# Where a group's value products stand among its logits, and what follows a group's last tile

## The chip, the cores and the metric

The kernel runs on one core of a Trainium2 chip, as one launch. The metric is the device time of one execution in microseconds (us). A core has TensorE (PE, matrix products), ScalarE (ACT), VectorE (DVE), GpSimd (POOL) and a queue that only issues transfers (SP). Each takes its own instructions in order and they meet at semaphores.

## The reference, cut to what matters

One layer: differential cross-attention of 64 queries over 6272 context rows (16 heads of width 8, each split into two halves of 4), then a small self-attention and a mixture of experts on 64 rows. The change lies in the cross-attention:

```
q1, q2 = q[..., :4], q[..., 4:];  k1, k2 = k[..., :4], k[..., 4:]
a1 = softmax(q1 k1^T / 2);  a2 = softmax(q2 k2^T / 2)        # 64 x 6272 for each head
out = ((a1 - lam * a2) v) * 0.8 ... @ out_proj
```

## The kernel before, in words

The 16 heads go in 8 **groups** of two heads. A group has 49 key tiles of 128 keys, taken in 13 **steps** p = 0 to 12 (`PAIRS`): twelve steps of four tiles and a last one of a single tile. Four kinds of PE work alternate:

- **Logits** (`logits`, L1071): one product of 64 contraction rows and 128 columns for a tile and a head. Head 0 uses the upper 64 rows of the array, head 1 the lower, so the two run side by side. A full step has eight. They fill one **ring entry** (a PSUM bank) for each head, entries e0 and e1 of the step; the ring has three (`RING`). An entry may be refilled when ACT has read it (`entry_free`, semaphore `ring_read`). The code issues two logits of e0 first (here: the **pair**), then, once e1 is free too, the other six (the **six**), which mark e0 full after four.
- **Exponentials** (L871): ACT reads an entry and writes 128x512 numbers to `probs`; two in a step, 128x128 in the last.
- **Value product** (`values`, L1087; here **V**): four tiles with all 128 contraction rows, fp32, onto one PSUM bank that sums over the group. It waits for both exponentials of its step. The last step's is small (L1094).
- **Unit** (`pass1`, L1042): 448 keys of *a later group's* raw logits, two products on both halves; DVE takes their maximum (L930). There are two buffers: a unit waits until the reduction two units back is done (`p1_empty`). 14 units make a group's maxima. When they are done DVE writes `negmax`, and PE makes the **max row** (`max_row`, L1056 and L1058), a ring entry from which ACT copies the group's scaled queries (L861). Without that copy no logit of that group can start.

When a group's 13 value products are done, ACT copies the sums out (`save_sums`, L877); the next group's first V waits for that copy. In the last group PE also makes the position-bias table (L1187) and seven products on the sums of the earlier groups (`sums`, L387).

All of this is one list written out by hand: PE's order is what the loop over g and p issues. Before, `ready` value products stand in each step between pair and six (in steps 0 and 12 behind the logits), the units stand at the end of the step, and the max row stands just ahead of step 12's logits. SP's loads of stacked keys (`kst`) for group 2 must land before its first unit, which is issued in step 10 of group 0. Units run ahead: those at the end of a group belong to the group after the next.

Of the kernel before, what the change touches and what calls it, by code (L numbers as in the profile page):

```python
# [15 lines left out]
T = 64  # L16
S = 6272
D = 128
H = 16
HD = D // H  # L20
SUB = HD // 2
GROUPS = H // 2
# [7 lines left out]
U = 2 * CHUNKS  # L30
# [20 lines left out]
PAIRS = 13  # L51
# [2 lines left out]
RING = 3  # L54
PROBS = 8
KBUF = 3
AHEAD = 4
LAG = 2
FIRST_VALUES = 4
SPLIT1 = 4 * CK  # L60
PER_SLOT = 2 * PAIRS + 1
LAST_E = PER_SLOT * GROUPS - 1
# [35 lines left out]
def perceiver_layer(nc, a_in, ctx_in, b_in, w1_in, w2_in, d_in, bias_scratch, kparts_dram, out):  # L98
    with ExitStack() as ctx:
# [103 lines left out]
        def d_(k, n):  # L203
            return wd[0:n, D_AT[k][0]:D_AT[k][1]]
# [120 lines left out]
        def entry(g, p, s):  # L325

            return PER_SLOT * g + 1 + 2 * p + s + (p == PAIRS - 1 and g < GROUPS - 1)

        def row_entry(g):

            return PER_SLOT * g - 2 if g else 0
# [9 lines left out]
        def bank(i):  # L341
            return p1[:, i // 2, i % 2, :] if i < 4 else ring[:, i - 4, :] if i < 7 else acc[:, :]
# [483 lines left out]
        @block.scalar  # L826
        def _(act):
            for c in range(2):
                load_context(act, c)
            act.wait_ge(table_in, 1)  # L830
            nc.scalar.activation(spare[:, :], spare[:, :], ACT.Exp)

            def save_values(t0, nt, src):

                dst = vall[:, t0:t0 + nt, :, :].rearrange("p t g (h v) -> p t (g h) v", v=VW)[:, :, :, 0:HD]
                nc.scalar.copy(dst, src.rearrange("p (t h v) -> p t h v", t=nt, v=HD)).then_inc(v_read, 1)  # L836

            act.wait_ge(wk_done, 2)
            for kind, u in ORDER:
                if kind in "kv":  # L840
                    i = UNITS.index((kind, u))
                    act.wait_ge(unit_full, i + 1)
                if kind == "k" and u % 2 == 0:
                    nc.scalar.activation(kparts[:, 0, UK * u:UK * u + UK], bank(UNIT_BANK[i])[:, 0:UK],  # L844
                                         ACT.Identity, bias=bk16[:, :]).then_inc(k_read, 1)
                elif kind == "k":
                    if u >= 4:
                        act.wait_ge(klo_odd, u // 2 - 1)
                    nc.scalar.activation(kf[:, u // 2 % 2, :], bank(UNIT_BANK[i])[:, 0:UK],  # L849
                                         ACT.Identity, bias=bk16[:, :]).then_inc(k_read, 1)  # L850
                elif kind == "v":
                    save_values(NT * u, NT, bank(UNIT_BANK[i]))
                elif (kind, u) == ("q", 1):
                    act.wait_ge(q_ps, 2)
                    act.wait_ge(qmask, 3)
                    nc.scalar.activation(qlow[:, 1:GROUPS, :], q_psum(1, GROUPS), ACT.Copy,
                                         scale=mlow16[:, 0:1]).then_inc(q_low, 1)

            def max_row(g):
                act.wait_ge(ring_full, row_entry(g) + 1)  # L860
                nc.scalar.copy(qmax[:, g % 2, :], ring[:, row_entry(g) % RING, 0:COLS]).then_inc(ring_read, 1)  # L861

            def exponents(g, p):
                q = PAIRS * g + p
                n = len(tiles_of(p))
                if q >= PROBS:
                    act.wait_ge(probs_free, q - PROBS + 1)
                for s in range(2):
                    e = entry(g, p, s)
                    act.wait_ge(ring_full, e + 1)  # L870
                    nc.scalar.activation(probs[:, q % PROBS, s, 0:n, :],  # L871
                                         ring[:, e % RING, 0:n * COLS].rearrange("p (i n) -> p i n", n=COLS),
                                         ACT.Exp, scale=SUB ** -0.5 / MSCALE).then_inc(ring_read, 1)

            def save_sums(g):
                act.wait_ge(probs_free, PAIRS * (g + 1))
                nc.scalar.copy(accs[:, g, :], acc[:, 0:2 * COLS]  # L877
                               ).then_inc(acc_saved, 1)

            max_row(0)  # L880
            for g in range(GROUPS):
                for p in range(PAIRS):
                    if p == PAIRS - 1 and g < GROUPS - 1:
                        max_row(g + 1)
                    exponents(g, p)
                    if g == 0 and p < len(LATE_V):
                        t0, nt = LATE_V[p]
                        act.wait_ge(unit_full, len(UNITS) + p + 1)
                        save_values(t0, nt, bank(7)[:, 0:nt * D])
                    if g > 0 and p == 1:  # L890
                        save_sums(g - 1)
                    if g == GROUPS - 1 and p == 5:
                        act.wait_ge(lam_s, 2)
                        nc.scalar.activation(lame[:, :], lamd[:, :], ACT.Exp).then_inc(lam_e, 1)
            save_sums(GROUPS - 1)
            tail_act(act)
# [99 lines left out]
        def _(pe):  # L996
# [64 lines left out]
            def entry_free(e):  # L1061

                if e >= RING:
                    pe.wait_ge(ring_read, e - RING + 1)
                else:
                    bank_read(pe, 4 + e % RING)
# [65 lines left out]
            max_row(0)  # L1132

            issued = 1 + max(u for k, u in ORDER if k == "m")
            waiting, used = [], 0
            for g in range(GROUPS):
                for p in range(PAIRS):
                    if g == 0:
                        ready = 0 if p < FIRST_VALUES else min(2, p - LAG + 1 - used)
                        target = issued + 1 + (p % 4 == 3)  # L1140
                    else:
                        ready = (1, 1, 0, 2)[p] if p < 4 else 1
                        target = U * (g + 1) + AHEAD + (p + 1) * U // PAIRS
                    if p == 0:
                        pe.wait_ge(ring_read, row_entry(g) + 1)
                    if p == PAIRS - 1:
                        if g < GROUPS - 1:
                            max_row(g + 1)
                        for s in range(2):
                            entry_free(entry(g, p, s))  # L1150
                            logits(g, p, s, 0).then_inc(ring_full, 1)
                    else:
                        entry_free(entry(g, p, 0))
                        for i in range(2):
                            logits(g, p, 0, i)
                    if p not in (0, PAIRS - 1):
                        for _ in range(ready):
                            values(*waiting.pop(0))
                            used += 1
                    if p < PAIRS - 1:  # L1160
                        entry_free(entry(g, p, 1))
                        for s, i in ((1, 0), (0, 2), (1, 1), (0, 3)):
                            last = logits(g, p, s, i)
                        last.then_inc(ring_full, 1)
                        for i in (2, 3):
                            last = logits(g, p, 1, i)
                        last.then_inc(ring_full, 1)
                    if p in (0, PAIRS - 1):
                        for _ in range(ready):
                            values(*waiting.pop(0))  # L1170
                            used += 1
                    waiting.append((g, p))
                    if g == 0 and p < len(LATE_V):
                        t0, nt = LATE_V[p]
                        if p > 0:
                            pe.wait_ge(v_read, V_BLOCKS + p)
                        else:
                            bank_read(pe, 7)
                        project_values(t0, nt, bank(7))
                    while issued < min(target, U * GROUPS):  # L1180
                        pass1(issued)
                        issued += 1
                    if g == GROUPS - 1:
                        if p == 4:
                            pe.wait_ge(p1_empty, U * GROUPS)
                            pe.wait_ge(d_in_s, 16)
                            pe.matmul(bank(1)[0:H, 0:2 * T - 1], d_("table", 32), d_("onehot", 32),  # L1187
                                      start=True, stop=True).then_inc(rel_ps, 1)
                            pe.wait_ge(b_in_s, 16)
                        if 5 <= p < 5 + GROUPS - 1:  # L1190
                            sums(pe, p - 5)
            while waiting:
                values(*waiting.pop(0))
            tail_pe(pe)
# [82 lines left out]
```

## Time and profile before

| | |
|---|---|
| median of 3 runs | 209.85 us (206.47 to 213.48) |
| profiled execution | 206.92 us, span 205.1 us |
| PE / DVE / ACT / POOL busy | 188.6 / 146.9 / 134.5 / 86.0 us |
| granted TensorE clock | 0.999 of 2.4 GHz over the span |
| groups of full rhythm | about 60 to 157 us |
| logits L1071 / value products L1087 / units L1042, PE busy | 62.3 / 58.3 / 45.3 us |

PE's busy time counts overlapping pipelined products, and their ends are modelled, so 92% does not mean that PE has no room. What to read instead are the starts: how long after one kind of work the next kind starts, and whose end released it.

### The profile page before, as it was taken

To read this page: it belongs to the slowest core of one execution; us is meant where nothing else is said; L and a number is where in the kernel's file an instruction comes from. 1 tells how busy PE (TensorE), PEld (TensorE's weight loads), DVE (VectorE), ACT (ScalarE), POOL (GpSimd) and SP (SyncE) were. 2 spreads that over 40 slices of the span, in tenths; PEclk is the share of its full clock that TensorE was granted. 3 is DMA by queue.
4 is the path that set the end of the run, shared out by engine and by line. 5 is a ranking of instruction groups with operands and counts; after the bars stand their busy time and mean duration, and the time that the engine had idled before them with its cause. 6 is when DMAs were issued, how large, how long until landed. Compare 5 with 4: busy or idle time off the path is not lost.

```text
span 205.1 us, 5762 instructions
## 1 busy us (share of the span) xinstructions
PE 188.6 (92%) x2468; PEld 99.4 (48%) x2468; DVE 146.9 (72%) x202; ACT 134.5 (66%) x272; POOL 86.0 (42%) x80
## 2 busy tenths in 40 slices
PE   7999999889889989999989999998997999887993
PEld 2254668644344434444434444444443466554882
DVE  5459788699898989989979979998980010355373
ACT  2265544767778968968977986996898867122330
POOL 6465568002099999878999990000000000101000
PEclk9999999999999999999999999999999999999999
DMA  6953139993993162253353004000000020000000
GB/s 198 415 152 55 28 51 100 222 415 105 378 274 114 17 245 54 80 151 138 102 136 127 3 3 157 3 0 3 0 3 5 2 54 0 0 3 2 3 3 6
DMA packets 6073, 19.53 MB, mean 95 GB/s; under 512 B 1952, under 2 KB 2720, under 8 KB 5664
## 3 DMA queue, kind: packets, MB, share of 16 engines
q1 hardware_dynamic: 4528, 13.79, 22.7%
q0 software_dynamic: 1232, 4.46, 7.3%
q10 hardware_dynamic: 288, 0.92, 1.5%
q8 instruction: 19, 0.31, 0.7%
q14 instruction: 6, 0.05, 0.1%
HBM read 14.31 MB, written 3.25 MB: 86 GB/s over the span
## 4 chain that ended last, share of the span: by engine, by line
PE 65%; DMA 10%; ACT 7%; issue 7%; DVE 5%; SPq 4%; POOL 1%; POOLq 0%; ACTq 0%; DVEq 0%
PE acc L1087 21%; PE ring L1071 16%; PE p L1042 9%; ACT probs L871 6%; DMA key_parts<-kparts 6%; PE ring L1002 5%; SPq L698 3%; DVE mx L930 3%; DMA wa<-a_in 2%; PE p L387 2%; DMA kst<-key_parts 2%; PE p L409 2%; PE ring L409 1%; PE p L1002 1%; PE acc L409 1%
## 5 line engine op out<-in xcount | busy, mean ns | idle before, releaser
L930 DVE TENSOR_REDUCE mx<-p 128x2 f32<-128x896 f32 x112 | 119.0, 1089 | 13.8 <-PE p L1042 10.8
L871 ACT ACTIVATE probs<-ring 128x512 f32<-128x512 f32 (+1 forms) x208 | 108.4, 574 | 25.6 <-PE ring L1071 22.3
L1071 PE MATMUL ring<-qmax,kst 64*128 64x128 f16 x784 | 62.3, 219 | 4.7 <-ACT probs L871 4.1
L1087 PE MATMUL acc<-probs,vall 128*18 128x256 f32 x768 | 58.3, 385 | 0.4
L1071 PEld LDWEIGHTS ring<-qmax,kst 64*128 64x128 f16 x784 | 34.1, 94 | 49.1 <-ACT probs L871 41.7
L1042 PE MATMUL p<-kst,qraw 64*128 64x448 f16 x224 | 45.3, 353 | 2.8 <-DVE mx L930 1.9
L569 POOL TENSOR_TENSOR rstd<-veps,power 64x1 f32<-64x1 f32 x3 | 1.7, 557 | 67.6 <-DVE veps L577 65.3
L797 POOL TENSOR_SCALAR ctxT<-ctxT 128x1024 f32<-128x1024 f32 (+1 forms) x9 | 23.6, 2623 | 7.1 <-DMA ctxT<-w_in 6.6
L1042 PEld LDWEIGHTS p<-kst,qraw 64*128 64x128 f16 x224 | 15.9, 93 | 15.3 <-issue 5.6
L1087 PEld LDWEIGHTS acc<-probs,vall 128*18 128x18 f32 x768 | 14.3, 96 | 11.1 <-issue 1.5
L789 POOL DMA_DIRECT2D ctxT<-w_in x9 | 5.6, 619 | 16.7 <-DMA key_parts<-kparts 14.6
L1002 PE MATMUL ring<-ctxT,wk 128*128 128x448 f32 x24 | 11.6, 578 | 0.0
L801 POOL TENSOR_TENSOR kparts<-ctxT,kparts 128x1024 f16<-128x1024 f32 (+1 forms) x5 | 9.7, 1939 | 0.4
L844 ACT ACTIVATE kparts<-ring,bk 128x448 f16<-128x448 f32 x6 | 3.8, 633 | 7.9 <-PE ring L1002 7.8
L801 POOL TENSOR_TENSOR ctxT<-ctxT 128x1024 f16<-128x1024 f32 x4 | 8.5, 2135 | 0.3
L586 DVE RECIPROCAL rec<-p 128x16 f32<-128x16 f32 x1 | 0.3, 258 | 11.0 <-PE p L387 11.0
L942 DVE SCALAR_TENSOR_TENSOR kparts<-ring,bk,kparts 128x448 f16<-128x448 f32 x6 | 4.1, 682 | 5.0 <-ACT kparts L844 5.0
L763 POOL CAST kparts<-accs 128x448 f16<-128x448 f32 x7 | 3.9, 563 | 8.6 <-ACT accs L849 8.6
L1011 PE MATMUL acc<-wa,ctxT 128*128 128x128 f32 x50 | 7.2, 285 | 0.3 <-ACT vall L836 0.3
L765 POOL TENSOR_TENSOR kparts<-accs,kparts 128x448 f16<-128x448 f32 x7 | 7.2, 1035 | 0.6
L1011 PEld LDWEIGHTS acc<-wa,ctxT 128*128 128x128 f32 x50 | 6.3, 191 | 1.9 <-issue 1.1
L1011 PE MATMUL ring<-wa,ctxT 128*128 128x128 f32 x48 | 6.8, 286 | 0.0
(198 smaller groups left out, 168.7 us busy)
## 6 DMA issues: line engine op xcount, KB each, us to landing
kst<-key_parts SPq DMA_DIRECT2D x12, 392.0 KB, 4.3
ctxT<-w_in POOLq DMA_DIRECT2D x8, 512.0 KB, 4.5
ctxT<-ctx_in SPq DMA_DIRECT2D x5, 448.0 KB, 7.4
key_parts<-kparts SPq DMA_DIRECT2D x1, 1792.0 KB, 11.1
key_parts<-kparts SPq DMA_DIRECT2D x1, 1344.0 KB, 12.6
ctxT<-ctx_in ACTq DMA_DIRECT2D x2, 448.0 KB, 5.0
kst<-kparts SPq DMA_DIRECT2D x14, 56.0 KB, 2.2
wb<-b_in SPq DMA_DIRECT2D x1, 614.5 KB, 10.2
```

The lines of the kernel that those rows point to most:

```text
L409: last = pe.matmul(out, w(wn), x(xn_), start=False, stop=True, skip_group_check=True)
L698: sp.dma_start(dst, src).then_inc(done, 16)
L765: nc.gpsimd.tensor_tensor(kparts[:, 1, k], kf[:, n % 2, :], kparts[:, 0, k], ALU.subtract).then_inc(klo_odd, 1)
L797: nc.gpsimd.tensor_scalar(w, w, WSCALE, None, ALU.mult).then_inc(w_scaled, 1)
L801: nc.gpsimd.tensor_tensor(part[:, 1, k0:k1], w, part[:, 0, k0:k1], ALU.subtract).then_inc(w_split, 1)
L871: nc.scalar.activation(probs[:, q % PROBS, s, 0:n, :], ring[:, e % RING, 0:n * COLS].rearrange("p (i n) -> p i n", n=COLS), ACT.Exp, scale ...
L930: nc.vector.tensor_reduce(mx[:, g % 2, :, u], p1[:, n % 2, :, 0:UK], AX.X, ALU.max).then_inc(p1_empty, 1)
L1002: pe.matmul(bank(UNIT_BANK[i])[:, 0:UK], wk16[:, :], ctxT[:, UK * u:UK * u + UK], start=True, stop=True).then_inc(unit_full, 1)
L1011: last = pe.matmul(dst[:, P * t:P * t + P], ctxT[:, k:k + P], a_("wv"), start=True, stop=True)
L1042: last = pe.matmul(p1[:, n % 2, s, 0:UK], qraw[tile(s), g, :], kst[tile(s), g % KBUF, UK * u:UK * u + UK], start=True, stop=True)
L1071: return pe.matmul(ring[:, entry(g, p, s) % RING, COLS * i:COLS * i + COLS], kst[tile(s), g % KBUF, P * t:P * t + P], qmax[tile(s), g % 2, :],
L1087: last = pe.matmul(sums_ps[row:row + 2 * VW, :, :], vall[:, t, g, :], probs[:, q % PROBS, :, i, :], start=(t < 4), stop=(t >= KT - 5), ski ...
```

## The change

The order of PE's work in the loop is rewritten; the instructions themselves and their numbers stay. (1) In groups 1 to 7 an even step from 2 on handles two value products, one between pair and six as before, one behind its unit; an odd step handles none, so its eight logits follow one another. Step 0 handles the two left from the group before, behind its unit. In group 0 all value products stand behind units. (2) At a group's end the order is max row, a unit, a value product, the two logits of step 12, a unit. Step 0 of the next group follows. Before, it was max row, two logits, a value product, two units. (3) ACT copies a group's sums after the next group's step 0 instead of step 1. (4) Units are dealt by a table (`UNITS_AT`), one in each step and one on each side of step 12, instead of by a target. In the last group the bias table and the sums come one step earlier, ahead of the value product.

```diff
-AHEAD = 4
-LAG = 2
-FIRST_VALUES = 4
+BETWEEN = range(2, PAIRS - 1, 2)
+FIRST_SUMS = 4
+UNITS_AT = ((1, 1, 1, 1, 1, 1, 2, 1, 1, 2, 1, 1), (1,) * 12, (0,) * 12)
+VALUES_AT = ((0, 0, 0, 0, 2, 2, 1, 1, 1, 1, 1, 0), (2, 0) + (1, 0) * 5, (2, 0) + (1, 0) * 5)
...
-                    if g > 0 and p == 1:
+                    if g > 0 and p == 0:
                         save_sums(g - 1)
...
+                for p in range(PAIRS - 1):
+                    entry_free(entry(g, p, 0))
+                    for i in range(2):
+                        logits(g, p, 0, i)
+                    if g > 0 and p in BETWEEN:
+                        next_values(1)
+                    entry_free(entry(g, p, 1))
...
                     waiting.append((g, p))
+                    units(UNITS_AT[kind][p])
...
+                    next_values(VALUES_AT[kind][p])
...
+                if g < GROUPS - 1:
+                    max_row(g + 1)
+                    units(1)
+                next_values(1)
+                for s in range(2):
+                    entry_free(entry(g, PAIRS - 1, s))
+                    logits(g, PAIRS - 1, s, 0).then_inc(ring_full, 1)
+                waiting.append((g, PAIRS - 1))
+                if g == 0:
+                    next_values(1)
+                units(1)
```

The two places where PE's order moves follow, as rows of the program (line, kind, out<-in by tile, size, count). `ring<-qmax,kst` are logits, `acc<-probs,vall` value products, `p<-kst,qraw` units. After the change the same code stands two lines lower.

PE, two steps in the middle of group 1, before:

```order
L1071 MATMUL ring<-qmax,kst 128x128 x2
L1087 MATMUL acc<-probs,vall 18x256 x4
L1071 MATMUL ring<-qmax,kst 128x128 x6
L1042 MATMUL p<-kst,qraw 128x448 x2
L1071 MATMUL ring<-qmax,kst 128x128 x2
L1087 MATMUL acc<-probs,vall 18x256 x4
L1071 MATMUL ring<-qmax,kst 128x128 x6
L1042 MATMUL p<-kst,qraw 128x448 x2
```

PE, the same two steps (even, then odd) in the change:

```order
L1073 MATMUL ring<-qmax,kst 128x128 x2
L1089 MATMUL acc<-probs,vall 18x256 x4
L1073 MATMUL ring<-qmax,kst 128x128 x6
L1044 MATMUL p<-kst,qraw 128x448 x2
L1089 MATMUL acc<-probs,vall 18x256 x4
L1073 MATMUL ring<-qmax,kst 128x128 x8
L1044 MATMUL p<-kst,qraw 128x448 x2
```

The second value product moved from between the odd step's pair and six to directly behind the even step's unit.

PE, the end of group 1 and the start of group 2, before, from the unit of step 11:

```order
L1042 MATMUL p<-kst,qraw 128x448 x2
L1056 MATMUL ring<-qraw,ident 128x128
L1058 MATMUL ring<-ident_m,negmax 128x128
L1071 MATMUL ring<-qmax,kst 128x128 x2
L1087 MATMUL acc<-probs,vall 18x256 x4
L1042 MATMUL p<-kst,qraw 128x448 x4
L1071 MATMUL ring<-qmax,kst 128x128 x8
L1087 MATMUL acc<-probs,vall 18x256 x4
L1042 MATMUL p<-kst,qraw 128x448 x2
L1071 MATMUL ring<-qmax,kst 128x128 x2
L1094 MATMUL acc<-probs,vall 18x64 x4
L1071 MATMUL ring<-qmax,kst 128x128 x6
```

PE, the same place in the change:

```order
L1044 MATMUL p<-kst,qraw 128x448 x2
L1058 MATMUL ring<-qraw,ident 128x128
L1060 MATMUL ring<-ident_m,negmax 128x128
L1044 MATMUL p<-kst,qraw 128x448 x2
L1089 MATMUL acc<-probs,vall 18x256 x4
L1073 MATMUL ring<-qmax,kst 128x128 x2
L1044 MATMUL p<-kst,qraw 128x448 x2
L1073 MATMUL ring<-qmax,kst 128x128 x8
L1044 MATMUL p<-kst,qraw 128x448 x2
L1089 MATMUL acc<-probs,vall 18x256 x4
L1096 MATMUL acc<-probs,vall 18x64 x4
L1073 MATMUL ring<-qmax,kst 128x128 x8
```

Between step 12's two logits and the next group's first eight there stood a value product and two units; now one unit stands there. The two products left from the old group follow the new group's first unit as one block.

## Rows read from the trace of the kernel before

**Rows 1.** The page: span of the profiled execution.
```profile
span 205.1 us, 5762 instructions
```

**Rows 2.** Timeline of PE, two steps in group 1: start us, us, engine, line, names, count.
```profile
79.50 0.28 PE L1071 MATMUL ring<-qmax,kst 64*128 64x128 f16 x2
79.71 0.63 PE L1087 MATMUL acc<-probs,vall 128*18 128x256 f32 x8
80.28 0.34 PE L1071 MATMUL ring<-qmax,kst 64*128 64x128 f16 x5
...
80.59 0.27 PE L1071 MATMUL ring<-qmax,kst 64*128 64x128 f16 x2
...
81.80 0.28 PE L1071 MATMUL ring<-qmax,kst 64*128 64x128 f16 x2
```

**Rows 3.** Timeline of ACT, the same stretch: one exponential, then it with the next.
```profile
80.66 0.60 ACT L871 ACTIVATE probs<-ring 128x512 f32<-128x512 f32 x1
...
80.66 1.08 ACT L871 ACTIVATE probs<-ring 128x512 f32<-128x512 f32 x2
```

**Rows 4.** Timeline of ACT over two group starts; [idle before <-releaser].
```profile
73.77 1.08 ACT L871 ACTIVATE probs<-ring 128x512 f32<-128x512 f32 x2 [1.04 <-PE ring L1071]
...
88.67 0.57 ACT L871 ACTIVATE probs<-ring 128x128 f32<-128x128 f32 x2
90.29 1.08 ACT L871 ACTIVATE probs<-ring 128x512 f32<-128x512 f32 x2 [1.05 <-PE ring L1071]
92.00 1.08 ACT L871 ACTIVATE probs<-ring 128x512 f32<-128x512 f32 x2 [0.63 <-PE ring L1071]
...
94.88 1.67 ACT L871 ACTIVATE probs<-ring 128x512 f32<-128x512 f32 x3 [0.53 <-PE ring L1071]
```

**Rows 5.** Timeline of PE at the end of group 1, step 11 and max row.
```profile
87.17 0.34 PE L1071 MATMUL ring<-qmax,kst 64*128 64x128 f16 x5
...
87.41 0.35 PE L1042 MATMUL p<-kst,qraw 64*128 64x448 f16 x1
87.69 0.23 PE L1056 MATMUL ring<-qraw,ident 128*128 128x128 f16 x1
```

**Rows 6.** Timeline of PE: two value products in a row, and the small one.
```profile
76.98 1.06 PE L1087 MATMUL acc<-probs,vall 128*18 128x256 f32 x16
77.97 0.23 PE L1071 MATMUL ring<-qmax,kst 64*128 64x128 f16 x2
...
91.38 0.31 PE L1094 MATMUL acc<-probs,vall 128*18 128x64 f32 x8
91.61 0.28 PE L1071 MATMUL ring<-qmax,kst 64*128 64x128 f16 x4
```

**Rows 7.** Timeline of DVE: reductions with a backlog, and one set off by a unit.
```profile
73.31 5.08 DVE L930 TENSOR_REDUCE mx<-p 128x2 f32<-128x896 f32 x5 [0.94 <-PE p L1042]
...
54.07 4.30 DVE L930 TENSOR_REDUCE mx<-p 128x2 f32<-128x896 f32 x4 [0.64 <-PE p L1042]
```

**Rows 8.** Timeline of PE and ACT at the end of group 0.
```profile
53.66 0.36 PE L1042 MATMUL p<-kst,qraw 64*128 64x448 f16 x2 [0.89 <-DMA kst<-key_parts]
...
55.51 0.23 PE L1056 MATMUL ring<-qraw,ident 128*128 128x128 f16 x1
...
55.95 0.43 PE L1071 MATMUL ring<-qmax,kst 64*128 64x128 f16 x2
...
57.55 0.60 ACT L871 ACTIVATE probs<-ring 128x512 f32<-128x512 f32 x1 [0.83 <-PE ring L1071]
```

**Rows 9.** Timeline of PE and ACT from step 10 of group 6 to the last copy.
```profile
151.52 0.27 PE L1071 MATMUL ring<-qmax,kst 64*128 64x128 f16 x2
...
162.75 0.61 PE L387 MATMUL p<-wb,accs 128*128 128x9 f32 x4
163.29 0.28 PE L1071 MATMUL ring<-qmax,kst 64*128 64x128 f16 x2
...
174.70 0.37 ACT L877 COPY accs<-acc 128x256 f32<-128x256 f32 x1 [0.62 <-PE acc L1094]
```

More of the change, by code:

```diff
@@ L1134, in _ @@
             issued = 1 + max(u for k, u in ORDER if k == "m")
-            waiting, used = [], 0
-            for g in range(GROUPS):
[L1137 to L1171, printed above, removed]
-                    waiting.append((g, p))
@@ new lines, in _, with units, next_values @@
+            waiting, summed = [], 0
+            def units(n):
+                nonlocal issued
+                for _ in range(min(n, U * GROUPS - issued)):
+                    pass1(issued)
+                    issued += 1
+            def next_values(n):
+                for _ in range(n):
+                    values(*waiting.pop(0))
+            for g in range(GROUPS):
+                kind = 0 if g == 0 else 2 if g == GROUPS - 1 else 1
+                pe.wait_ge(ring_read, row_entry(g) + 1)
+                for p in range(PAIRS - 1):
[5 more added lines that the diff above has]
+                    entry_free(entry(g, p, 1))
+                    for s, i in ((1, 0), (0, 2), (1, 1), (0, 3)):
+                        last = logits(g, p, s, i)
+                    last.then_inc(ring_full, 1)
+                    for i in (2, 3):
+                        last = logits(g, p, 1, i)
+                    last.then_inc(ring_full, 1)
+                    waiting.append((g, p))
+                    units(UNITS_AT[kind][p])
+                    if g == GROUPS - 1 and p == FIRST_SUMS - 1:
+                        pe.wait_ge(p1_empty, U * GROUPS)
+                        pe.wait_ge(d_in_s, 16)
+                        pe.matmul(bank(1)[0:H, 0:2 * T - 1], d_("table", 32), d_("onehot", 32),
+                                  start=True, stop=True).then_inc(rel_ps, 1)
+                        pe.wait_ge(b_in_s, 16)
+                    elif g == GROUPS - 1 and FIRST_SUMS <= p < FIRST_SUMS + GROUPS - 1:
+                        sums(pe, p - FIRST_SUMS)
+                    next_values(VALUES_AT[kind][p])
@@ L1179, in _ @@
                         project_values(t0, nt, bank(7))
[L1180 to L1191, printed above, removed]
+                if g < GROUPS - 1:
[9 more added lines that the diff above has]
+                units(1)
             while waiting:
```

## The prediction

> **What bounds the kernel now.** I read the page first, then the timelines of PE, ACT and DVE over one group, then the two ends (group 0, last group). The span is 205.1 us [rows 1], the execution 206.92. Groups follow each other every 90.29 − 73.77 = 16.52 us [rows 4]. Inside a group two things are to be seen.
>
> In the middle, two steps take 81.80 − 79.50 = 2.30 us, and that is a circle of waits, not a busy engine [rows 2, 3]. A pair at 79.50 is followed .21 later by V (79.71), that .57 later by the six (80.28), these .38 later by the step's first exponential (80.66). The second starts .49 behind (80.66 + 1.08 − .59 = 81.15) and lasts .59; its end at 81.74 frees the entry that the pair two steps on fills, .06 later at 81.80. Sum: .21 + .57 + .38 + .49 + .59 + .06 = 2.30. PE alone needs .21 + .57 + .31 (six to pair, 80.28 to 80.59) = 1.09 a step, so it idles a little.
>
> At the group's start it is another matter: ACT sits idle 1.05, .63 and .53 us before the exponentials of steps 0, 1 and 3 [rows 4], each time for logits that PE has not made. Two units and V stand ahead of step 0's logits there, so twelve steps at 1.15 (13.8) become 16.52 with the small step.
>
> **The change, part by part.** No product is added or dropped; only places move. I lay the new order out by the durations of the rows. Besides those above: six to unit .24 and unit to an operation on all 128 rows .28 (87.17, 87.41, 87.69) [rows 5]; V to V .99 − .57 = .42, small V to logits .23 [rows 6]; max row to what follows .44 [rows 8]; unit to its reduction .41 (53.66 to 54.07), reductions 1.0 apart with a backlog, (5.08 − 1.08)/4, each 1.09 long [rows 7]; small exponentials .29 apart, .28 long [rows 4]. A semaphore costs .06 as above. Three costs no row shows. *V behind a unit*: at the least .07, as for a pair there (.31 − .24), at the most .57, as for logits behind V; I take .28, since the max row is the same case, a 128-row product behind a unit. *Pair to six with nothing between*: between 0 and .21; I take .11, half. *Single logits to their exponential*: .32, one round of logits less than .38.
>
> *The middle.* Time 0 is the pair of step 10 (even). V .21, six .78, unit 1.02, second V 1.30, exponentials 1.16 and 1.65, ending 1.76 and 2.24. Step 11: pair 1.30 + .57 = 1.87, six 1.98 (its entry is free at 1.82), unit 2.22, exponentials 2.36 and 2.85, ending 3.44. The next pair could go at 1.98 + .31 = 2.29 by PE and at 2.24 + .06 = 2.30 by ACT. The even step's circle is unchanged, so the two steps still cost 2.30: **no gain in the middle**, and PE has .01 left there where it had .12 (2.30 − 2 × 1.09). The second V wants the exponentials of the step before, over at 3.44 − 2.30 + .06 = 1.20; it comes at 1.30.
>
> *The seam.* Max row 2.50, 13th unit 2.94, V 3.22, step 12's logits 3.79 and 3.85, their exponentials 4.11 and 4.40, ending 4.39 and 4.68. The 14th unit 3.91. Reductions start 1.43, 2.63, 3.63, 4.63. Step 0: pair 4.19, six 4.39 + .06 = 4.45, exponentials 4.83 and 5.32. Its unit waits for the 13th's reduction, 3.63 + 1.09 + .06 = 4.78. Then V 5.06, small V 5.48. Step 1: pair 5.71, six 5.82, exponentials 6.20 and 6.69, ending 6.80 and 7.28. ACT's copy of the sums, now one step earlier, comes behind the small V at 5.80 and ends 6.17 (.37 long [rows 9]), before exponential 6.20 needs ACT; V of step 2 waits for it until 6.23. Step 2: pair 6.13, V 6.34, six 6.91, unit 7.15, second V 7.43, exponentials 7.29 and 7.78, ending 8.37. Step 3: pair 8.00, six 8.11. Step 4: pair 8.37 + .06 = 8.43, and the middle's rhythm is there. Three pairs of steps later, 8.43 + 6.90 = 15.33, step 10 comes round. **15.33 against 16.52: 1.19 less a group.**
>
> *From end to end.* From the first exponential of group 1 (57.55 [rows 8]) to step 10 of group 6 (151.52 [rows 9]) it was 93.97. Now it is 15.33 − 4.83 = 10.50, and five groups of 15.33: 87.15. Gain **6.82**.
>
> *Group 0.* Its step 10 holds a unit that waits for the keys of group 2; they land at 53.66 [rows 8] from a chain of transfers that PE does not feed. Whatever the new order wins ahead of that is covered by the transfer. Behind it now stand a V at 53.94, step 11 (54.51, six 54.62, unit 54.86), max row 55.14, unit 55.58, V 55.86, step 12's logits 56.43 and 56.49, another V 56.64, unit 57.21, pair 57.49, six 57.60, exponential 57.98. It was 57.55: **loss .43**.
>
> *Last group.* No units; in seven steps a product on sums stands: pair, V .21, six .57, sums .31, pair .54 (162.75 to 163.29 [rows 9]), 1.63 a step, PE without a gap. Now two steps are .21 + .57 + .31 + .54 + .57 + .11 + .31 + .54 = 3.16 instead of 3.26. Three and a half such pairs: gain **.35**. The seam into this group has no units and so less to win; I count nothing there (between 0 and .4).
>
> The tail behind 174.70 is the same work. SP's loads and POOL's weight preparation keep their order; the key loads are released by step 12's logits, now some 1.2 us sooner each group, ten steps before their first unit. ACT's queue changes by the copy's place alone, costed above.
>
> Sum: 206.92 − 6.82 + .43 − .35 = **200.2** for a profiled execution. The median before, 209.85, lies 2.93 above its profiled execution, the lowest run .45 below. I forecast **200.5 us**.
>
> *A rule against it.* In [rows 5] the max row starts .28 behind the last unit, when that unit's columns are through and some tenth of a microsecond more. The Trainium skill, "TensorE: Matmul & The Clock Gate", section "Part 3: Packing small matmuls — row/col tiling", says that a weight load is pulled ahead of running products only when their row groups do not conflict, "or the background weight buffer" is its target. By the first clause each V put behind a unit is a bad neighbour, since it wants both halves at once, and the rows agree; the sum stands at 200.2. By the second it would follow a unit as closely as a pair does, which is the third rival.
>
> **The rivals.**
> *Slower: V behind a unit is dear.* It stands seven times a group: behind the units of steps 2, 4, 6, 8, 10 and 0, and behind the 13th. PE has .01 left in the middle, so each tenth above .28 costs .7 a group. At .45 the gain is gone (7 × .17 = 1.19). At the upper bound, .57, a group costs 7 × .29 − 1.19 = .84 more; over 5.7 groups (6.82/1.19) that is 4.8, with .43 − .35 added 211.8, 2.4% over 206.92. Against it: the max row is the same kind of neighbour and takes .28. For it: no V ever stands there in this trace.
> *About the same: the reductions fall behind in the seam.* Five units stand within 3.76 us there (1.02 to 4.78) and five reductions need 4.0 or more. If DVE is one unit late, step 0's unit waits for the 14th's reduction and the two old V, ACT's copy and step 2 all move by 1.0. Then a group gains .19, in all 1.1: 205.9, −0.5%. For it: DVE is the second busiest engine. Against: from a backlog it takes units 1.0 apart [rows 7] and the middle gives it 1.15.
> *Faster still: V follows a unit after .07.* The middle stays at 2.30, but the seam loses .21 twice on its path (13th unit, unit of step 0): .42 × 5.7 = 2.4, so 197.8.
>
> **How the numbers follow.** Forecast .66, faster still .10, about the same .17, dear V .07. "Faster by over 2%" is below 205.7 for the median (some 202.8 against the profiled execution); 2% is also about what a measurement of this kernel can tell from no change. The first two cases lie there: .76. Of "dear V" .04 is taken as beyond 2% slower; the rest, .03, and the third case make .20. The range reaches from the faster rival less .45 and a little, 197.0, up to 205.5: the forecast with the scatter of the runs and most of the way to the late reductions.
>
> **What would show it.** Right: pairs of full steps still 2.30 apart; ACT's idle of 1.05, .63 and .53 at a group's start falls to a few tenths each, with some .6 before step 12's exponentials; groups 15.3 apart; the unit of group 0's step 10 still starts near 53.7 behind a transfer; last group's sums steps 3.16 a pair. V behind a unit .28 after it decides the first and third rival, the wait of step 0's unit for DVE the second. Wrong: two steps at 2.5 or more, or groups still 16 apart with the idle moved to another step.

## The result and the profile after

The changed kernel takes **197.56 us** (median of 4 runs, 197.02 to 198.41); the kernel before takes 208.43 in the same comparison (median of 4 runs, 206.47 to 213.48). Some executions of either kernel run at a lower granted clock and some us longer; the ratio, 0.956 (0.951 to 0.960), and the times below leave those out. The profiled execution takes 197.72 us where that of before took 206.92, so 9.20 us are to be placed. The forecast was 200.5, and 6.7 us on the profiled execution.

By the page after, the span is 195.9 us, 9.2 shorter than in [rows 1], with the same 5762 instructions. PE's logits are still what ends most of the idle time ahead of ACT's exponentials (11.9 of 15.9 us).

The timeline of PE over two steps in the middle of group 2, from the pair of an even step to the next:

```profile
93.31 0.28 PE L1073 MATMUL ring<-qmax,kst 64*128 64x128 f16 x2
...
94.08 0.34 PE L1073 MATMUL ring<-qmax,kst 64*128 64x128 f16 x5
94.20 0.35 PE L1044 MATMUL p<-kst,qraw 64*128 64x448 f16 x1
94.26 0.22 PE L1073 MATMUL ring<-qmax,kst 64*128 64x128 f16 x1
94.31 0.35 PE L1044 MATMUL p<-kst,qraw 64*128 64x448 f16 x1
94.59 0.63 PE L1089 MATMUL acc<-probs,vall 128*18 128x256 f32 x8
95.15 0.40 PE L1073 MATMUL ring<-qmax,kst 64*128 64x128 f16 x8
95.39 0.36 PE L1044 MATMUL p<-kst,qraw 64*128 64x448 f16 x2
95.61 0.28 PE L1073 MATMUL ring<-qmax,kst 64*128 64x128 f16 x2
```

Two steps take 95.61 − 93.31 = 2.30 us, as in [rows 2]. The second V starts .28 after the unit's last product (94.31 to 94.59), the middle of the three prices that the forecast had weighed. And one thing to come back to: from the odd step's eight logits to the unit it is .24 (95.15 to 95.39), from the even step's six to the unit's second product .23 (94.08 to 94.31), the same but for rounding.

The timeline of ACT over two group starts, which answers to [rows 4]:

```profile
70.77 0.27 ACT L863 CAST qmax<-ring 128x128 f16<-128x128 f32 x1
...
73.54 12.57 ACT L873 ACTIVATE probs<-ring 128x512 f32<-128x512 f32 x22
85.99 0.27 ACT L863 CAST qmax<-ring 128x128 f16<-128x128 f32 x1
86.67 0.45 ACT L873 ACTIVATE probs<-ring 128x128 f32<-128x128 f32 x2 [0.40 <-PE ring L1073]
87.39 1.09 ACT L873 ACTIVATE probs<-ring 128x512 f32<-128x512 f32 x2 [0.27 <-PE ring L1073]
88.41 0.37 ACT L879 COPY accs<-acc 128x256 f32<-128x256 f32 x1
```

Before, ACT stood idle 1.05, .63 and .53 us at a group's start [rows 4]; now it is .40 before step 12's exponentials and .27 before step 0's, and behind the copy 22 exponentials follow without a listed stop (73.54). A group takes 85.99 − 70.77 = 15.22 us instead of 16.52.

The timeline of PE at the same seam: the unit of step 11, the 13th unit and V, the 14th unit and step 0's pair, step 0's unit and V, then the V of step 2 and the pair of step 4:

```profile
84.77 0.36 PE L1044 MATMUL p<-kst,qraw 64*128 64x448 f16 x2
...
85.49 0.36 PE L1044 MATMUL p<-kst,qraw 64*128 64x448 f16 x2
85.78 0.63 PE L1089 MATMUL acc<-probs,vall 128*18 128x256 f32 x8
...
86.41 0.35 PE L1044 MATMUL p<-kst,qraw 64*128 64x448 f16 x2
86.60 0.27 PE L1073 MATMUL ring<-qmax,kst 64*128 64x128 f16 x2
...
87.31 0.36 PE L1044 MATMUL p<-kst,qraw 64*128 64x448 f16 x2
87.60 0.63 PE L1089 MATMUL acc<-probs,vall 128*18 128x256 f32 x8
...
88.92 0.63 PE L1089 MATMUL acc<-probs,vall 128*18 128x256 f32 x8
...
91.01 0.28 PE L1073 MATMUL ring<-qmax,kst 64*128 64x128 f16 x2
```

Step 10's pair had started at 82.69, so step 4's (91.01) stands 8.32 behind it; the forecast had 8.43. The V of step 2 (88.92) goes .14 after ACT's copy ends (88.41 + .37 = 88.78), so the copy is out of its way by a little.

The two ends, from the timelines of PE and ACT: the unit of group 0's step 10 and the first exponential of group 1, then a pair of steps with sums in the last group and the last copy.

```profile
52.91 0.36 PE L1044 MATMUL p<-kst,qraw 64*128 64x448 f16 x2 [1.01 <-DMA kst<-key_parts]
...
56.98 1.09 ACT L873 ACTIVATE probs<-ring 128x512 f32<-128x512 f32 x2 [0.63 <-PE ring L1073]
...
143.58 0.28 PE L1073 MATMUL ring<-qmax,kst 64*128 64x128 f16 x2
...
154.72 0.28 PE L1073 MATMUL ring<-qmax,kst 64*128 64x128 f16 x2
...
157.80 0.28 PE L1073 MATMUL ring<-qmax,kst 64*128 64x128 f16 x2
...
165.50 0.37 ACT L879 COPY accs<-acc 128x256 f32<-128x256 f32 x1 [0.52 <-PE acc L1096]
```

With [rows 8, 9] they split the 9.20 us:

| stretch | before | after | gain | forecast |
|---|---|---|---|---|
| start to first exponential of group 1 | 57.55 | 56.98 | .57 | −.43 |
| to the pair of step 10, group 6 (151.52; 143.58) | 93.97 | 86.60 | 7.37 | 6.82 |
| to the last copy (174.70; 165.50) | 23.18 | 21.92 | 1.26 | .35 |

Of the first row, .75 comes from the transfer that the unit of step 10 waits for: it landed at 52.91 instead of 53.66. Behind it the path took 4.07 instead of 3.89.

### The profile page after: what moved, and what is told of

Same layout as the page of the kernel before. It is cut to its first block, busy times and chain, and to the rows that moved or that the text cites. A ratio compares the mean times of both kernels' runs of the same rounds, so it can differ in the third digit from the quotient of the medians.

```text
span 195.9 us, 5762 instructions
## 1 busy us (share of the span) xinstructions
PE 183.2 (94%) x2468; PEld 93.8 (48%) x2468; DVE 146.2 (75%) x202; ACT 135.3 (69%) x272; POOL 86.1 (44%) x80
## 4 chain that ended last, share of the span: by engine, by line
PE 71%; DMA 11%; issue 6%; SPq 4%; ACT 4%; DVE 2%; POOL 1%; POOLq 0%; ACTq 0%; DVEq 0%
PE acc L1089 24%; PE ring L1073 17%; PE p L1044 10%; DMA key_parts<-kparts 6%; PE ring L1004 6%; ACT probs L873 3%; SPq L700 3%; DMA wa<-a_in 2%; PE p L389 2%; DMA kst<-key_parts 2%; PE p L411 2%; PE ring L411 1%; PE ring L1060 1%; PE p L1004 1%; PE acc L411 1%
## 5 line engine op out<-in xcount | busy, mean ns | idle before, releaser
L873 ACT ACTIVATE probs<-ring 128x512 f32<-128x512 f32 (+1 forms) x208 | 107.7, 571 | 15.9 <-PE ring L1073 11.9
L1089 PE MATMUL acc<-probs,vall 128*18 128x256 f32 x768 | 59.8, 385 | 0.4 <-ACT probs L873 0.3
L1073 PE MATMUL ring<-qmax,kst 64*128 64x128 f16 x784 | 52.5, 219 | 1.5 <-ACT probs L873 0.4
L1073 PEld LDWEIGHTS ring<-qmax,kst 64*128 64x128 f16 x784 | 28.4, 94 | 46.1 <-ACT probs L873 38.8
L1044 PE MATMUL p<-kst,qraw 64*128 64x448 f16 x224 | 42.9, 352 | 1.5 <-DMA kst<-key_parts 1.0
L1089 PEld LDWEIGHTS acc<-probs,vall 128*18 128x18 f32 x768 | 13.3, 96 | 16.4 <-ACT probs L873 9.1
L1044 PEld LDWEIGHTS p<-kst,qraw 64*128 64x128 f16 x224 | 13.8, 94 | 8.3 <-issue 3.0
L791 POOL DMA_DIRECT2D ctxT<-w_in x9 | 5.6, 621 | 16.7 <-DMA key_parts<-kparts 14.6
```

The source lines that it names most:

```text
L873: nc.scalar.activation(probs[:, q % PROBS, s, 0:n, :], ring[:, e % RING, 0:n * COLS].rearrange("p (i n) -> p i n", n=COLS), ACT.Exp, scale ...
L1044: last = pe.matmul(p1[:, n % 2, s, 0:UK], qraw[tile(s), g, :], kst[tile(s), g % KBUF, UK * u:UK * u + UK], start=True, stop=True)
L1073: return pe.matmul(ring[:, entry(g, p, s) % RING, COLS * i:COLS * i + COLS], kst[tile(s), g % KBUF, P * t:P * t + P], qmax[tile(s), g % 2, :],
L1089: last = pe.matmul(sums_ps[row:row + 2 * VW, :, :], vall[:, t, g, :], probs[:, q % PROBS, :, i, :], start=(t < 4), stop=(t >= KT - 5), ski ...
```

## The experiments

The theory: the middle of a group is a circle of waits at 2.30 for two steps, so pairing the value products gives next to nothing there; the gain lies at the seam, in its order and in the place of ACT's copy. The rivals: the gain is that of paired products (fewer changes between kinds of work), or that of the copy alone. The dealing of units by a table, part (4) of the change, was not tried by itself; the middle has one unit a step either way. All edits are made to the changed kernel.

**The change again, beside the next three.**

> The changed kernel itself, as the base that the other runs of this call are compared with on one chip. Every theory expects 197.6 us within 1 us, and the same group period, 15.22 us.

Measured: 198.20 to 198.80 (three runs); the kernel before 205.58 and 207.41 on that chip. The scale holds.

**New seam, old middle.** One V between pair and six in every step from 2 on, groups 1 to 6.

```diff
-                    if g > 0 and p in BETWEEN:
+                    if kind == 1 and p > 1 or kind == 2 and p in BETWEEN:
```

(and the units of those groups have no V behind them from step 2 on)

> The change with its new seam kept, but in groups 1 to 6 each of the steps 2 to 11 has one value product between pair and six, as before the change, instead of two in the even steps. Theory A (the seam gave all, the middle runs at the 2.30 us circle pair, V, six, exponentials, pair either way): group period 15.2 us within 0.1, time within 0.8 us of the change. Theory B (gathering two value products in one of two steps gave a good part, since PE switches between kinds less often): two steps take more than 2.35 us, each group 0.5 us or more longer, time 200.5 us or more.

Measured: 197.70 and 199.18, the first profiled, with the change's own span (195.9). The timeline of ACT:

```profile
70.18 0.27 ACT L863 CAST qmax<-ring 128x128 f16<-128x128 f32 x1
...
85.51 0.27 ACT L863 CAST qmax<-ring 128x128 f16<-128x128 f32 x1
86.29 0.45 ACT L873 ACTIVATE probs<-ring 128x128 f32<-128x128 f32 x2 [0.50 <-PE ring L1073]
```

A group takes 15.33 against the change's 15.22, and the .11 is seen at one place: ACT waits .50 instead of .40 for step 12's logits. The pairing that names the change is worth .11 a group, some .6 in all (the runs themselves, 197.70 and 199.18 beside 198.20 to 198.80, cannot tell it).

**Old seam, new middle and new copy.**

```diff
                 if g < GROUPS - 1:
                     max_row(g + 1)
-                    units(1)
-                next_values(1)
...
-                if g == 0:
-                    next_values(1)
-                units(1)
+                next_values(1 + (g == 0))
+                units(2)
```

> The change with the order at a group's end put back: max row, step 12's two logits, value product, two units; the middle, step 0 and the copy of the sums stay as changed. Theory A: step 0's six come 0.4 us later, its unit waits for the 13th's reduction 1.0 us longer, and step 1 starts about 1.1 us later; seven seams, so 204 to 206 us. Theory B: most of the gain stays, 200 us or less.

Measured: 204.72 to 207.50, median 206.03. The timelines of PE (the unit of step 0) and ACT at the seam after group 1:

```profile
91.45 0.36 PE L1044 MATMUL p<-kst,qraw 64*128 64x448 f16 x2 [0.78 <-DVE mx L932]
...
72.65 0.27 ACT L863 CAST qmax<-ring 128x128 f16<-128x128 f32 x1
...
89.00 0.27 ACT L863 CAST qmax<-ring 128x128 f16<-128x128 f32 x1
...
90.76 1.09 ACT L873 ACTIVATE probs<-ring 128x512 f32<-128x512 f32 x2 [1.04 <-PE ring L1073]
92.55 0.37 ACT L879 COPY accs<-acc 128x256 f32<-128x256 f32 x1 [0.70 <-PE acc L1096]
```

The group is back at 16.35. Two idle times of ACT make it: 1.04 before step 0's exponentials, as in [rows 4], and .70 ahead of the copy. The second is the mechanism of the "late reductions" rival: two units in a row ahead of step 0, whose own unit then waits .78 for DVE, with the old group's last V and the copy queued behind it. 1.04 + .70 against .40 + .27 is 1.07 of the 1.13 between 16.35 and 15.22.

**New seam, copy in its old place.**

```diff
-                    if g > 0 and p == 0:
+                    if g > 0 and p == 1:
                         save_sums(g - 1)
```

> The change with ACT's copy of the old group's sums put back behind step 1's exponentials. Theory A (the copy sits on the path of the new order, because the value product of step 2 waits for it): that value product starts 1.2 us later in each of seven groups, 205 to 207.5 us, group period 16.4. Theory B (the copy's place is only ACT time, .37 us, off the path): within 1 us of the change, period 15.2.

Measured: 207.33 (one run). The timelines of PE and ACT:

```profile
92.78 0.63 PE L1089 MATMUL acc<-probs,vall 128*18 128x256 f32 x8 [1.29 <-ACT accs L879]
...
71.96 0.27 ACT L863 CAST qmax<-ring 128x128 f16<-128x128 f32 x1
...
88.52 0.27 ACT L863 CAST qmax<-ring 128x128 f16<-128x128 f32 x1
...
92.26 0.38 ACT L879 COPY accs<-acc 128x256 f32<-128x256 f32 x1
```

A single line of ACT's order takes back everything: 16.56 a group. ACT does step 1's exponentials first, the copy ends at 92.64, V of step 2 waits 1.29 us for it, and the six behind V wait too. So the two parts do not add up: with either one alone a group takes 16.35 or 16.56 (16.52 before), with both 15.22. Where one is missing, its wait is the one that ends last.

**V behind a unit, doubled.** Both products of two steps behind the even step's unit.

```diff
-                    if g > 0 and p in BETWEEN:
+                    if kind == 2 and p in BETWEEN:
```

(and `VALUES_AT` deals two to the units of even steps)

> The change with both value products of an even step behind its unit in groups 1 to 6, none between pair and six. Fewest switches of kind on PE: six to V .52, V .42, V .57, pair to six .11, six to pair .31, .11 make 2.04 us for two steps. Theory A (circles of waits bound the middle): the odd six waits behind both V, its exponential's end frees the next even six; six to V .52, V .42, V .57, pair .11, six to exponential .38, exponential .60, semaphore .06 make 2.66 us for two steps, so 1.8 us more in each of six groups, 207 to 209 us. Theory B (PE's switches bound): 2.1 to 2.2 us for two steps, 194 to 196 us.

Measured: 208.98 to 211.50. The timeline of PE:

```profile
95.81 0.40 PE L1073 MATMUL ring<-qmax,kst 64*128 64x128 f16 x8
...
96.95 0.34 PE L1073 MATMUL ring<-qmax,kst 64*128 64x128 f16 x5 [0.45 <-ACT probs L873]
...
97.19 0.35 PE L1044 MATMUL p<-kst,qraw 64*128 64x448 f16 x1
97.47 1.06 PE L1089 MATMUL acc<-probs,vall 128*18 128x256 f32 x16
98.46 0.40 PE L1073 MATMUL ring<-qmax,kst 64*128 64x128 f16 x8
```

Two steps now take 98.46 − 95.81 = 2.65, .35 more than in the change, as Theory A had it (2.66). The neighbour is not what is dear: V starts .28 behind the unit's second product (97.19 to 97.47) as everywhere. PE waits .45 at the six (96.95) for an entry that ACT still reads, and then does two V (.99, to 98.46) ahead of the next logits. A V between pair and six stands in just that wait.

**One V behind each unit, none between.**

```diff
-                    if g > 0 and p in BETWEEN:
-                        next_values(1)
```

(and `VALUES_AT` deals one to each unit of steps 1 to 10)

> The change with no value product between pair and six at all: one behind the unit of each step from 1 to 10 (two in step 0, none in 11, the seam as changed), in groups 1 to 7. Theory A (the 2.30 us circle exists only where a value product stands between pair and six; and eight logits in a row cost PE no more than six): a step is logits to unit .235, unit to V .285, V to logits .56, 1.08 us, two steps 2.16; from six to next six by ACT 1.04, so PE becomes the bound; group period 14.6 to 14.8 us, 193.5 to 195.5 us. Theory C (V behind its own step's unit is too close to the exponentials it reads, margin .08 us by the marks, and waits for them): two steps 2.3 us or more, 198 us or more.

Measured: 196.34 (one run). It was repeated, with the change beside it:

> The changed kernel once more, as the base of this call: 197.0 to 199.0 us.

> The kernel with one value product behind each unit again, on one chip with the change. By its first trace two steps take 2.215 us instead of 2.30 and a group 14.95 instead of 15.22: six periods 1.6 us and the last group some .5 us shorter, so 195 to 196.5 us and 0.7 to 1.3% below the change. If nothing of that holds on the same chip, within 0.3% of the change.

Measured: 195.19 to 196.29 (six runs), the change on that chip 197.69 and 198.86. The timelines of PE and ACT:

```profile
92.36 0.40 PE L1073 MATMUL ring<-qmax,kst 64*128 64x128 f16 x7
...
94.58 0.40 PE L1073 MATMUL ring<-qmax,kst 64*128 64x128 f16 x7
...
70.57 0.27 ACT L863 CAST qmax<-ring 128x128 f16<-128x128 f32 x1
73.39 12.24 ACT L873 ACTIVATE probs<-ring 128x512 f32<-128x512 f32 x22
85.52 0.27 ACT L863 CAST qmax<-ring 128x128 f16<-128x128 f32 x1
```

Two steps take 94.58 − 92.36 = 2.22 (1.14 and 1.08) and a group 14.95. Theory A has the mechanism, but its 2.16, a group of 14.6 to 14.8 and 193.5 to 195.5 us were too low: in the longer of the two steps the lower half's first logit starts .06 late, because ACT has only just read its entry. Theory C did not come: V starts .28 behind its unit here too (92.66 to 92.94). PE's work for a step is .24 (eight logits) + .28 (unit) + .56 (V) = 1.08, no less than the 1.09 of pair, V, six and unit in the forecast; but no V stands any more between an entry that comes free and the logits that fill it, and ACT's 22 exponentials take 12.24 where they took 12.57 in the change. This beats the change by about 2 us.

**The keys of group 2 stacked earlier**, from SBUF instead of from the copy in HBM, on top of the last edit.

```diff
+            sp.wait_ge(kst_set[2], 1)
+            for a in range(2):
+                stack_part(2, a, 0, S, kparts, kst_in[2])
...
-            sp.wait_ge(kst_set[2], 1)
-            for a in range(2):
-                stack_part(2, a, 0, S, kparts_dram, kst_in[2])
```

> The kernel of one value product behind each unit, and in addition group 2's keys are stacked from SBUF ahead of the spreading of keys to DRAM instead of from DRAM behind it (GpSimd then also waits for them before it reuses that memory). Theory A (the unit of step 10 in group 0 waits for that transfer and for nothing else): PE's wait of .9 to 1.0 us before it is gone, 0.8 to 1.2 us less than the kernel without this, 192.5 to 194.5 us. Rival: the later spreading delays the weights or group 3's keys and nothing is won.

> The same with group 2's keys stacked early. In its first trace the unit of step 10 in group 0 started 1.1 us sooner, but PE then waited for DVE at the 13th unit, which started 0.8 us sooner than in the change. So 0.5 to 1.0 us below the kernel without it, 194 to 195.7 us.

Measured: 194.35 to 195.37, ratio to the kernel before 0.943 (0.938 to 0.949); the first forecast, 192.5 to 194.5, was a little too low. Beside the last kernel, six runs each: 194.39 to 196.75 against 195.19 to 196.29, medians 195.10 and 195.97. These ranges overlap, so the times alone do not show the .87. The timeline of PE in group 0:

```profile
53.86 0.36 PE L1045 MATMUL p<-kst,qraw 64*128 64x448 f16 x2 [0.20 <-DVE mx L933]
```

The wait for the transfer, 1.08 in the trace without this edit, is gone. The 13th unit now waits .20 for DVE's reductions instead, and comes at 53.86 where it came at 54.85. So a second wait stood behind the first, but a small one: .99 is left of the gain there, and the last copy of the program comes 1.00 earlier (162.32 instead of 163.32). This is the lowest median found.

**The last group alone.** One V between pair and six in each step of the last group.

```diff
-                    if g > 0 and p in BETWEEN:
+                    if kind == 2 and p > 1 or kind == 1 and p in BETWEEN:
```

> The change with one value product in each step from 2 on between pair and six in the last group alone. In the change the last group's two steps with sums take 3.07 us by the trace, in the kernel before 3.28. If that comes from eight logits in a row costing PE no more than six (the pair alone costs .21), it goes back to 3.27 to 3.28 here, and from step 10 of group 6 to the last copy it is 22.4 to 22.8 us instead of 21.93. If it comes from the sums standing ahead of the value product, it stays near 3.07 and 21.93.

Measured: 199.09 (one run). The timeline of PE, steps with sums, and the last copy of ACT:

```profile
144.12 0.28 PE L1073 MATMUL ring<-qmax,kst 64*128 64x128 f16 x2
...
155.55 0.28 PE L1073 MATMUL ring<-qmax,kst 64*128 64x128 f16 x2
...
158.83 0.28 PE L1073 MATMUL ring<-qmax,kst 64*128 64x128 f16 x2
...
166.85 0.37 ACT L879 COPY accs<-acc 128x256 f32<-128x256 f32 x1 [0.52 <-PE acc L1096]
```

Two steps take 3.28 (158.83 − 155.55) and the end of the program, from step 10's pair in group 6, 22.73; in the change 3.08 and 21.92. So the pairing, worth little where waits set the pace, is worth .81 us here, where PE has no gap: .20 for every two steps, a whole pair's time. The rival, the place of the sums, is not what does it: from the sums to what follows it is .54 before a V and before a pair alike (in the change 152.75 to 153.29, and 154.18 to 154.72).

## Why the prediction was right, and where its sizes were off

**No gain in the middle: right.** 2.30 stayed 2.30. Putting the old middle back costs .11 a group, and that at the seam.

**The gain is at the seam: right.** 15.22 forecast as 15.33, and ACT's idle fell as forecast (.40 where "some .6" stood; the working had the .27 of the copy of the queries inside its .6). What the forecast told only as a cost, the copy one step earlier, is one of two halves of the gain: with the copy in its old place the seam's order gains nothing. The working had it in place (V of step 2 waits until 6.23 for it); it did not say that without this move all would be lost.

**V behind a unit .28: right, and it decided two rivals.** Each of the 48 places in the change shows .28 to .29, among them 94.31 to 94.59, 85.49 to 85.78 and 87.31 to 87.60. The dear V (.57) and the close V (.07) are both out. The .07 was no like case: it counts from the unit's second product, on the lower half, to a pair that uses the upper half alone. Where both products of a unit start together, a pair follows after .19 (86.41 to 86.60). V takes .09 more, and the weight loads on PE show where that goes (timeline of PEld, the loads of that pair's first logit and of the V at 87.60):

```profile
86.41 0.09 PEld L1073 LDWEIGHTS ring<-qmax,kst 64*128 64x128 f16 x1
...
87.60 0.09 PEld L1089 LDWEIGHTS acc<-probs,vall 128*18 128x18 f32 x1 [0.20 <-issue]
```

The pair's load starts at 86.41, while the unit's product still runs on the same half, and is hidden behind it. V's load starts only with V, and its .09 comes on top. The Trainium skill, "TensorE: Matmul & The Clock Gate", section "Part 3: Packing small matmuls — row/col tiling", has two clauses that pull apart here, and the trace does not go with either alone: a row group in common does not hold the pair's load back, and V's load is not pulled ahead. In this trace a load runs ahead between products of the same shape, 64 rows or 128, and not where the shape changes from unit to V.

**Late reductions: did not come, but only by the seam's order.** Step 0's unit waited for the 13th reduction, as laid out, and no longer: it starts 4.62 behind step 10's pair (87.31 − 82.69) where 4.78 was forecast. With two units ahead of step 0 the rival's mechanism appears at once, at .78 instead of its 1.0.

**Pair to six .11: the mis-sized term.** It was taken as half of 0 to .21. For the exponential it holds. From the odd step's first logit (95.15) to its exponential it is .49, the working's .11 + .38:

```profile
95.64 0.60 ACT L873 ACTIVATE probs<-ring 128x512 f32<-128x512 f32 x1
```

But the working put it ahead of the unit as well, and for PE it is 0: eight logits pass in .24, as six do. The rows say why: of the six, two stand on the upper half of the array and four on the lower. At 94.20, .12 behind them, the unit's first product already starts on the upper half, ahead of the last logit (94.26), its second at 94.31 on the lower. So four logits on one half set the .24; with the pair in front it is four on each. The pair alone uses the upper half only, and costs .21 when V follows. So each odd step is .1 shorter than forecast: PE's slack in the middle is about .12, not .01; the seam's unit of step 11 comes at 2.08 instead of 2.22 and everything behind it .11 to .16 sooner, 5 × .11 = .55 over the groups (7.37 − 6.82); the last group's pairs of steps take 3.08 instead of 3.16.

**Last group .35: too small.** It was 1.26. The seam into it, counted as nothing between 0 and .4, gave .38: from step 10's pair to the last group's first exponential it is 4.34 (143.58 to 147.92) instead of 4.72 (151.52 to 156.24). The pairing gave .81, as put back above: .70 of it in the steps with sums, .20 for each two (3.28 to 3.08) instead of .10. The last .07 is not placed.

**Group 0 −.43: the wrong sign, mostly by the transfer.** Behind the transfer the path grew by .18, not .43. Of these .25, .11 is the mis-sized term, at step 11's unit. Another .08 is a second one: the working lets step 0's pair follow its unit after .28, the price that it has for V, and it follows after .20 (56.30 to 56.50). The rest lies in pieces of a few hundredths. The transfer itself landed .75 earlier. Its landing moves from run to run: 52.39 to 53.66 over nine traces that keep these transfers, 53.55 with the old seam put back, 52.79 in another execution of the change. Only one of them has the old order in group 0, and it is the latest, so whether the order has a part in the .75 is not shown.

The three differences, 1.00 + .55 + .91, are the 2.46 by which the gain was larger than the sum had it (9.20 against 6.74). The direction and the place were right; the range held the result near its lower end. That the time came close to the 197.8 of the third rival is chance: its close V is in no place, and .75 of the gain is one execution's transfer.

## What to carry to other kernels

Where two engines hand work back and forth, count the idle of the waiting engine stretch by stretch: a reordering pays where that idle is, not where the moved instructions are many. Look for the second wait behind the one you remove, and move both: here either part alone gained .2 or nothing, and both 1.3 a group. When a product fills only one half of the array, its price depends on what stands beside it; do not halve an unknown, lay out the starts on each half.

## What the runs showed that was not expected

- Eight logits on two row halves pass PE in .24 us, as long as the six, while two on one half followed by V cost .21.
- A value product of 128 rows starts .28 to .29 behind a unit at all 48 places of the change, a pair of 64 rows .19 to .20 where nothing else holds it; the .09 between them is a weight load that is not hidden.
- The landing of the group 2 keys, with the same transfers ahead of it, varied between 52.39 and 53.66 us over nine traces, .6% of the time by itself.
- ACT's 22 exponentials of the middle took 12.57 us in the change and 12.24 with V behind every unit, with no stop listed in either: gaps too short to be listed hold .33 us of a group.
